# Two-tile ring slots with 16 KB DMA rows, and PE expanding two tiles together, in a covariance-attention kernel

## What was changed

The ring becomes 12 slots of 2 MB: one slot holds the same channel block of two neighbouring tiles. One transfer moves one slot, 16 KB for each partition. Only the loads of the last two tiles of the last image, and the stores that go out from SP in the last image, remain transfers of one tile with 8 KB rows. A slot can be loaded again once the store of both tiles has landed. PE expands in the order (a, k=0), (b, k=0), (a, k=1), (b, k=1) for tiles a and b = a+1, with the projections, `theta` and moments of two tiles placed between them; VectorE, ScalarE and GpSimd follow this order. VectorE now adds the second half of every odd tile, in place of the second half of every block 0, so that each engine's number of adds stays the same. Near the end of an image `theta` of the last two tiles is interleaved with the first projections in a new function. The last image keeps its order of single tiles. The total size of the ring and the arithmetic are the same.

```diff
@@ -26,13 +26,31 @@
     PAIR = 2 * CHUNK
     HALVES = TILE // PAIR
 
-    UNITS = TILES * KB
-    SLOTS = 24
+    WIDE = 2 * TILE
+    UNITS = TILES // 2 * KB
+    SLOTS = 12
 
     LAG = 2
     LAST = TILES - 1
     LAST_IMAGE = IMAGES - 1
-    assert KB == 2 and HALVES == 2
+    assert KB == 2 and HALVES == 2 and LAG == 2
+
+
+    def single_load(image, n):
+        return image == LAST_IMAGE and n >= TILES - 2
+
+    def single_store(image, n):
+        return image == LAST_IMAGE
+
+
+
+    def expands(image):
+        if image == LAST_IMAGE:
+            return [(image, n, k) for n in range(TILES) for k in range(KB)]
+        return [(image, n + i, k) for n in range(0, TILES, 2) for k in range(KB) for i in range(2)]
+
+    ORDER = [step for image in range(IMAGES) for step in expands(image)]
+    PLACE = {step: i for i, step in enumerate(ORDER)}
 
 
 
@@ -40,39 +58,51 @@
         if half == 0:
             return True
         if image < LAST_IMAGE:
-            return k == 0
+            return n % 2 == 1
         return n == 0 and k == 0 or n == LAST and k == 1
 
 
     FREE = 1
     MADE = {}
     dve_made = act_made = FREE
-    for image in range(IMAGES):
-        for n in range(TILES):
-            for k in range(KB):
-                for half in range(HALVES):
-                    if by_vector(image, n, k, half):
-                        dve_made += 1
-                    else:
-                        act_made += 1
-                    MADE[image, n, k, half] = dve_made if by_vector(image, n, k, half) else act_made
+    for image, n, k in ORDER:
+        for half in range(HALVES):
+            if by_vector(image, n, k, half):
+                dve_made += 1
+            else:
+                act_made += 1
+            MADE[image, n, k, half] = dve_made if by_vector(image, n, k, half) else act_made
 
     def tiles(image, n):
         return image * TILES + n
 
     def units(image, n, k):
-        return tiles(image, n) * KB + k
+        return tiles(image, n) // 2 * KB + k
 
     def slot(image, n, k):
         return units(image, n, k) % SLOTS
 
 
-    def marks(image, n, k):
-        return 16 * (units(image, n, k) // SLOTS + 1)
-
-
     def unit(u):
-        return u // UNITS, u % UNITS // KB, u % KB
+        return u // UNITS, u % UNITS // KB * 2, u % KB
+
+
+
+    WHOLE = 2
+
+    def counted(single):
+        marks, table = {}, {}
+        for u in range(IMAGES * UNITS):
+            image, n, k = unit(u)
+            for i in range(2):
+                part = i if single(image, n) else WHOLE
+                key = part, u % SLOTS
+                if part != WHOLE or i == 0:
+                    marks[key] = marks.get(key, 0) + 16
+                table[image, n + i, k] = *key, marks[key]
+        return table
+
+    LOADED, STORED = counted(single_load), counted(single_store)
 
     SOFTMAX_SCALE = 1.0 / (M * float(IC) ** 0.5)
...
@@ -88,7 +118,7 @@
             return ctx.enter_context(nc.semaphore(name))
 
 
-        ring = sb("ring", [P, SLOTS, TILE])
+        ring = sb("ring", [P, SLOTS, WIDE])
         y_sb = sb("y_sb", [P, 2, CHUNK])
         t_sb = sb("t_sb", [P, CHUNK])
         GROUPS = CHUNK // P
...
@@ -125,9 +155,10 @@
         ps_col = ps_s[0:IC, 196:197]
         ps_v = ps_s[:, 256:256 + C]
 
-        x_loaded = [sem(f"x_loaded{s}") for s in range(SLOTS)]
-        stored = [sem(f"stored{s}") for s in range(SLOTS)]
-        last_stored = [sem(f"last_stored{u}") for u in range(UNITS)]
+        x_loaded = {key: sem(f"x_loaded{key[0]}_{key[1]}") for key in sorted({(p, s) for p, s, _ in LOADED.values()})}
+        stored = {key: sem(f"stored{key[0]}_{key[1]}")
+                  for key in sorted({STORED[step][:2] for step in ORDER if step[0] < LAST_IMAGE})}
+        last_stored = [sem(f"last_stored{u}") for u in range(TILES * KB)]
         weights_loaded = sem("weights_loaded")
         zeroed = sem("zeroed")
...
@@ -153,14 +184,24 @@
         DVE_STEPS = 4
 
 
+        def tile_of(image, n, k):
+            return ring[:, slot(image, n, k), bass.ts(n % 2, TILE)]
+
+        def wide_of(image, n, k):
+            return ring[:, slot(image, n, k)]
+
+
+
         def spare(n):
-            return (IMAGES * UNITS + n) % SLOTS
+            return LAST_IMAGE - 1, TILES // 2 + n // 4 * 2, n // 2 % 2
 
         def shift_of(image, n, k):
-            return ring[:, spare(n), bass.ts(k, PAIR)] if image == LAST_IMAGE else shift[:]
+            if image < LAST_IMAGE:
+                return shift[:]
+            return ring[:, slot(*spare(n)), n % 2 * TILE + k * PAIR:n % 2 * TILE + (k + 1) * PAIR]
 
         def block_of(image, n, k, half):
-            return ring[:, slot(image, n, k), bass.ts(half, PAIR)]
+            return tile_of(image, n, k)[:, bass.ts(half, PAIR)]
 
         block = ctx.enter_context(nc.Block())
...
@@ -168,13 +209,20 @@
         def _(sp):
             def load(u):
                 image, n, k = unit(u)
-                s = slot(image, n, k)
-                sp.dma_start(ring[:, s], x_blocks[image, :, k, bass.ts(n, TILE)]).then_inc(x_loaded[s], 16)
+                if single_load(image, n):
+                    for i in range(2):
+                        part, s, _ = LOADED[image, n + i, k]
+                        sp.dma_start(tile_of(image, n + i, k), x_blocks[image, :, k, bass.ts(n + i, TILE)])\
+                            .then_inc(x_loaded[part, s], 16)
+                else:
+                    part, s, _ = LOADED[image, n, k]
+                    sp.dma_start(wide_of(image, n, k), x_blocks[image, :, k, bass.ts(n // 2, WIDE)])\
+                        .then_inc(x_loaded[part, s], 16)
 
             def store_last(n, k):
                 sp.wait_ge(out_added, MADE[LAST_IMAGE, n, k, 0])
                 sp.wait_ge(out_added if by_vector(LAST_IMAGE, n, k, 1) else shift_added, MADE[LAST_IMAGE, n, k, 1])
-                sp.dma_start(out_blocks[LAST_IMAGE, :, k, bass.ts(n, TILE)], ring[:, slot(LAST_IMAGE, n, k)])\
+                sp.dma_start(out_blocks[LAST_IMAGE, :, k, bass.ts(n, TILE)], tile_of(LAST_IMAGE, n, k))\
                     .then_inc(last_stored[n * KB + k], 16)
 
             for u in range(SLOTS):
...
@@ -182,30 +230,45 @@
             for u in range(IMAGES * UNITS - SLOTS):
 
                 image, n, k = unit(u)
-                sp.wait_ge(stored[slot(image, n, k)], marks(image, n, k))
+                for i in range(2 if single_store(image, n) else 1):
+                    part, s, marks = STORED[image, n + i, k]
+                    sp.wait_ge(stored[part, s], marks)
                 load(u + SLOTS)
 
             for n in range(TILES):
                 for k in range(KB):
                     store_last(n, k)
-            for s in range(SLOTS):
-                sp.wait_ge(stored[s], 16 * ((LAST_IMAGE * UNITS - 1 - s) // SLOTS + 1))
-            for u in range(UNITS):
+            for key in stored:
+                sp.wait_ge(stored[key], max(STORED[step][2] for step in ORDER
+                                            if step[0] < LAST_IMAGE and STORED[step][:2] == key))
+            for u in range(TILES * KB):
                 sp.wait_ge(last_stored[u], 16)
 
         @block.gpsimd
         def _(pool):
             def add_shift(image, n, k):
-                made = MADE[image, n, k, 1]
                 x_of = block_of(image, n, k, 1)
-                pool.wait_ge(wy_copied, made)
+                pool.wait_ge(wy_copied, MADE[image, n, k, 1])
                 pool.tensor_tensor(x_of, x_of, shift_of(image, n, k), ALU.add).then_inc(shift_added, 1)
 
+            def made(image, n, k):
+                for half in range(HALVES):
+                    pool.wait_ge(out_added if by_vector(image, n, k, half) else shift_added, MADE[image, n, k, half])
+
             def store(image, n, k):
-                s = slot(image, n, k)
-                pool.wait_ge(out_added, MADE[image, n, k, 0])
-                pool.wait_ge(out_added if by_vector(image, n, k, 1) else shift_added, MADE[image, n, k, 1])
-                pool.dma_start(out_blocks[image, :, k, bass.ts(n, TILE)], ring[:, s]).then_inc(stored[s], 16)
+
+                if single_store(image, n):
+                    for i in range(2):
+                        part, s, _ = STORED[image, n + i, k]
+                        made(image, n + i, k)
+                        pool.dma_start(out_blocks[image, :, k, bass.ts(n + i, TILE)], tile_of(image, n + i, k))\
+                            .then_inc(stored[part, s], 16)
+                else:
+                    part, s, _ = STORED[image, n, k]
+                    for i in range(2):
+                        made(image, n + i, k)
+                    pool.dma_start(out_blocks[image, :, k, bass.ts(n // 2, WIDE)], wide_of(image, n, k))\
+                        .then_inc(stored[part, s], 16)
 
             pool.memset(ident[:], 0.0).then_inc(zeroed, 1)
...
@@ -213,25 +276,28 @@
```

(106 more changed lines are left out.)

## What the kernel has to compute

```python
g_x = einsum('ic,bcm->bim', g_w, xf) + g_b
t = einsum('ic,bcm->bim', theta_w, xf) + theta_b
mu = mean(t, axis=-1)
sigma = einsum('bim,bjm->bij', t, t) / m - mu[:, :, None] * mu[:, None, :]
attn = softmax(sigma / sqrt(ic), axis=-1)
y = einsum('bij,bjm->bim', attn, g_x)
w_y = einsum('ci,bim->bcm', w_w, y) + w_b
out = w_y + xf
```

## The kernel as it stood

| | |
|---|---|
| median of 3 runs | 1293.44 us (1290.04 to 1295.39) |
| profiled execution, its time / its span | 1289.75 us / 1288.0 us |
| busy: PE, DVE, POOL, ACT | 1048.5 (81%), 575.9 (45%), 450.2 (35%), 332.1 us (26%) |
| DMA busy share, in tenths, of 40 slices | 9 in all but the last two (6 and 9) |
| bytes over HBM | 268.57 MB read, 268.44 MB written, 417 GB/s over the span |
| loads from SP | 256 of 1024 KB, 11.3 us median from issue to landing |
| stores from GpSimd | 240 of 1024 KB, 32.3 us median |
| stores from SP (last image) | 16 of 1024 KB, 5.1 us median |

### Profiler output for the unedited kernel

The page is one execution under the profiler, slowest core; times in us unless marked ns, Lnnn a source line. Parts: engine busy times, 40 slices in busy tenths (PEclk is TensorE's granted clock), DMA queues, the critical chain, the costliest instruction groups (busy, mean ns, idle before and its releaser), DMA issues.

```text
span 1288.0 us, 17448 instructions
## 1 busy us (share of the span) xinstructions
PE 1048.5 (81%) x7392; PEld 358.4 (28%) x7392; DVE 575.9 (45%) x605; ACT 332.1 (26%) x456; POOL 450.2 (35%) x381
## 2 busy tenths in 40 slices
PE   5898978879688796877969779698796977969775
PEld 1332323323222232222323223222232222322221
DVE  1363635526264362543626436254362643626434
ACT  1232322213122231222313223122131322313233
POOL 0152533415244151442514415144151442514337
PEclk9999999979999898999989989889898988989988
DMA  9999999999999999999999999999999999999969
GB/s 392 421 417 425 426 426 427 426 427 425 426 426 426 426 426 426 426 426 416 423 426 424 427 403 426 426 409 426 416 422 425 421 425 416 415 426 420 425 283 392
DMA packets 73997, 538.14 MB, mean 418 GB/s; under 512 B 8224, under 2 KB 8384, under 8 KB 8384
## 3 DMA queue, kind: packets, MB, share of 16 engines
q1 hardware_dynamic: 39168, 285.23, 53.1%
q0 software_dynamic: 34560, 251.67, 46.5%
q10 hardware_dynamic: 192, 0.13, 0.0%
HBM read 268.57 MB, written 268.44 MB: 417 GB/s over the span
## 4 chain that ended last, share of the span: by engine, by line
DMA 49%; PE 35%; DVE 7%; ACT 3%; POOL 3%; issue 2%; SPq 1%; DVEq 0%; POOLq 0%
DMA out_dram<-ring 34%; DMA ring<-in_x_dram 15%; PE ps_out L272 14%; PE ps_y L253 11%; PE ps_t L236 5%; DVE ring L416 5%; PE ps_s L243 4%; POOL ring L202 3%; ACT shift L352 1%; PE ps_s L285 1%; SPq L172 1%; DVE tT L408 1%; ACT t_sb L335 1%; PE ps_s L279 1%; ACT t_sb L364 1%
## 5 line engine op out<-in xcount | busy, mean ns | idle before, releaser
L416 DVE SCALAR_TENSOR_TENSOR ring<-ps_out,weights_sb,ring 128x1024 f32<-128x1024 f32 x378 | 471.0, 1273 | 198.4 <-PE ps_out L272 197.2
L272 PE MATMUL ps_out<-y_sb,v_sb 32*128 32x512 f32 x2048 | 360.3, 649 | 49.1 <-DVE ring L416 38.5
L236 PE MATMUL ps_t<-ring,weights_sb 128*32 128x512 f32 x2048 | 270.4, 634 | 119.1 <-DMA ring<-in_x_dram 111.3
L208 POOL DMA_DIRECT2D out_dram<-ring x240 | 132.9, 554 | 628.8 <-DVE ring L416 566.4
L202 POOL TENSOR_TENSOR ring<-ring,shift 128x1024 f32<-128x1024 f32 x120 | 282.7, 2355 | 167.6 <-ACT shift L352 167.6
L408 DVE STREAM_TRANSPOSE tT<-t_sb 128x512 f32<-128x512 f32 x128 | 91.2, 713 | 456.6 <-ACT t_sb L335 430.3
L253 PE MATMUL ps_y<-ring,weights_sb 128*32 128x512 f32 x2048 | 284.1, 668 | 0.0
L352 ACT ACTIVATE shift<-ps_out,weights_sb 128x1024 f32<-128x1024 f32 x120 | 133.8, 1115 | 527.9 <-PE ps_out L272 527.9
L243 PE MATMUL ps_s<-tT 128*128 128x129 f32 x1024 | 155.1, 296 | 41.8 <-DVE tT L408 41.6
L272 PEld LDWEIGHTS ps_out<-y_sb,v_sb 32*128 32x128 f32 x2048 | 107.3, 186 | 248.7 <-issue 104.7
L243 PEld LDWEIGHTS ps_s<-tT 128*128 128x128 f32 x1024 | 130.3, 199 | 164.1 <-DVE tT L408 107.3
(11 more groups left out here) (25 smaller groups left out, 51.0 us busy)
## 6 DMA issues: line engine op xcount, KB each, us to landing
ring<-in_x_dram SPq DMA_DIRECT2D x256, 1024.0 KB, 11.3
out_dram<-ring POOLq DMA_DIRECT2D x240, 1024.0 KB, 32.3
out_dram<-ring SPq DMA_DIRECT2D x16, 1024.0 KB, 5.1
weights_sb<-in_weights_dram ACTq DMA_DIRECT2D x1, 98.0 KB, 5.2
w_sb<-in_w_wT_dram ACTq DMA_DIRECT2D x1, 32.0 KB, 5.7
```

Of the source, the lines that this page charges most:

```text
L208: pool.dma_start(out_blocks[image, :, k, bass.ts(n, TILE)], ring[:, s]).then_inc(stored[s], 16)
L236: mm = pe.matmul(ps_t[q * IC:(q + 1) * IC, :], theta_sb[:, k, :], chunk(image, n, k, q), start=(k == 0), stop=(k == KB - 1))
L272: mm = pe.matmul(ps_out[:, half, c, :], v_sb[rows, bass.ts(k, P)], y_sb[rows, n % 2, :], start=True, stop=True)
L416: dve.scalar_tensor_tensor(out=x_of, in0=ps_out[:, half, :, :], scalar=w_bias[:, k:k + 1], in1=x_of, op0=ALU.add, op1=ALU.add).then_inc(ou ...
```

## On the chip

New time over old: 1.0111, so slower.

The changed kernel took 1306.68 us (median of 4 runs, 1302.41 to 1312.74) beside 1294.41 us of the kernel before: a ratio of 1.0111, 95% interval [1.0068, 1.0154]. It is slower by about 1.1%. Its profiled execution has a span of 1300.2 us, 12.2 us more than before.

The account below looks back on a forecast made before the run. The prediction took the DMA engines to bound the kernel where the change acts (share 1.01, 425 GB/s). Its terms were 1293 - 12 + 3 = 1284 us, with the likeliest case put at 1283 us, range 1268 to 1299 us.

Parts of the forecast that it names:

- The engines lose a fixed part of every 8 KB row, so rows of 16 KB give back about 1%, 12 us: In the 1220 us ahead of the last image's end phase: half the rows and small packets go, 1%, -12 us.
- Pairing tiles on PE costs nothing in the middle, since the backlog of stores absorbs it: In the middle, PE's schedule has slack: stores queue 32.47 us from issue to landing, so later issue costs nothing.
- At the end the last loads wait in pairs, which costs 3 us: At the end, the last four loads wait in pairs for 2 MB stores: up to 5 us, 3 counted.
- The strongest way to the other side: No row cost; gaps of a third of a microsecond in 15 images, 5 us at end: 1303 us; slower by over 0.5%: 0.15.

## Afterwards

### Why the prediction was wrong

The prediction was 1283 us, faster by 0.8%; the kernel became slower by 1.1%. The main cause is two things, each of about half a per cent: PE's waits for VectorE, which come with expanding two tiles together (0.65% with that order alone), and the last loads, whose rows of 8 KB shared the DMA engines with stores in rows of 16 KB (0.5%, from 1.0111 to 1.0058 when they were lengthened). The steps of the prediction, each in bold in a few words:

**The engines lose a fixed part of every 8 KB row, so rows of 16 KB give back about 1%, 12 us.** The faster rate is there, the gain is not. Loads alone rose from 421 to 429 GB/s and the best slices of the program from 426 or 427 GB/s to between 429 and 431 GB/s, about 1%. But over the middle of the program, 80 to 1228 us, the mean rate was 423 GB/s before and 424 GB/s after, since short dips stand behind the attention of many images. For one of them, the rows of after and then of before:

```profile
216.00:232.00 16.00, 12.56 (x68) 2.99 (x64) 8.80 (x7) 4.05 (x5) 5.83 (x4) 0.74 1.00 398
```

```profile
216.00:232.00 16.00, 16.00 (x134) 5.42 (x136) 9.46 (x9) 6.46 (x9) 7.68 (x8) 1.00 1.01 424
```

**Pairing tiles on PE costs nothing in the middle, since the backlog of stores absorbs it.** This step failed: the term was put at nothing. With the new order of PE alone, and all transfers of 1 MB in rows of 8 KB as before, the kernel took 1.0065 [1.0038, 1.0091] of the time before. Two tiles expanded back to back make PE wait for VectorE to empty the banks: 149.1 us over the program in place of 38.5 us in the changed kernel, 149.8 us with the order alone. The room in PE's schedule was the time it stood waiting for loads, 111.3 us before; 15.2 us of it are left. So PE's round of an image is now about as long as that of the DMA engines: PE's share of the chain that ended last rose from 35% to 57%. The time now follows the granted clock: with that order alone the runs at 0.928 to 0.935 took 1292.61 to 1299.00 us, those at 0.915 to 0.917 took 1303.07 to 1306.71 us. With the projections and `theta` then moved between the two expansions, the wait of this kernel with 1 MB transfers fell to 103 us, the ratio to 1.0025 [1.0011, 1.0039], and a run at 0.916 took 1297.44 us. The 19% in which PE was not busy were read as room; what had to be read was what PE waited for in them. Time spent waiting for the DMA was room, and the new waits for VectorE used it up.

**At the end the last loads wait in pairs, which costs 3 us.** Right in place, far too small: the last load landed 12.5 us later. The main reason is not the pair but the length of the rows. The last four loads kept rows of 8 KB and met stores with rows of 16 KB. While both queues had work, the 16 engines took as many packets of one as of the other (383 and 383 between 1220 and 1240 us), so the stores got 5.65 MB and the loads 2.87 MB; in the kernel before, with rows of 8 KB in both, 733 and 729 packets were 5.34 and 5.32 MB. The last load, which the attention and the whole last expansion wait for, needed 25.79 us in place of 11.08 us, and when it had landed few stores were left: the engines moved 84 GB/s from 1240 to 1260 us. With those loads in rows of 16 KB, still in pairs and nothing else changed, the last load took 15.53 us and the kernel 1.0058 [1.0029, 1.0087] of the time before. The Trainium skill, page "DMA: Bandwidth & Descriptors", section "Queues, rings and completion order", says that each DMA engine goes round the queues that have work and switches from one to the next only between packets. By that page such a packet is a group of descriptors, and not the single row that the profile counts. The trace agrees as to the turns, by its counts of 383 and 383; how many rows make a turn no run here shows.

**The start** was not in the prediction, and played no part in the time. The first store leaves 8.7 us later (66.5 against 57.8 us) and the engines stand at 250 GB/s from 58 to 80 us where they had 412. Yet with transfers of 1 MB for the first image, which closed most of that hole, the ratio was 1.0120 [1.0092, 1.0147], no better than the change.

The strongest way to the other side that the prediction named, 1303 us through gaps at the attentions and a later end, came within 4 us of the measured 1306.68 us. It had the places right, but the mechanisms in them (PE's wait for VectorE, turns by rows) were not in it, so the closeness of its number is in part luck.

How the two halves add up depends on the clock. In the profiled execution of the change, at 0.929, the last load was even issued 2 us earlier than before, and the end alone made the 12.2 us; with the last loads lengthened, an execution at the same clock was 7.9 us shorter. At 0.915 to 0.918 lengthening them was worth about 2 to 3 us, most likely because PE set the time there. The two shares of half a per cent are averages over such executions.

The 2 MB slots with rows of equal length come out even under the paired order (1.0058 with them, 1.0065 without); under the old order of one tile at a time they cost 2.1%. A likely reason, not tested by itself, is that the store of a first block then waits for the next tile.

What stays open: how the remaining 0.6% divides, since the two repairs were not run together; what brings the lower clock; and why stores of 1 MB beside loads of 2 MB (1.0113) win nothing, though the last loads and the stores beside them had rows of equal length there. The trace of that kernel places the loss, but does not explain it: beside the kernel with the last loads lengthened its span is 8.8 us longer and PE is busy for 8.9 us longer (1053.8 against 1044.9 us), with the same waits for VectorE. Its three slowest runs, 1304.42 to 1304.67 us, had a granted clock of 0.926 to 0.931, so a low clock does not account for it.

### What to carry to other kernels

When two queues share the DMA engines, the longer rows take the larger part: give the transfers on the critical path, here the loads at the end of the work, rows at least as long as those they run beside. Before an engine with 80% busy is called free, look at what it waits for in the rest: only the time that it waits for the bottleneck is room (111.3 us here), and new waits on another engine use it up (110.6 us here). Ask whether a new order puts the producer and the consumer of one buffer back to back. A hole in the DMA's busy share is worth something only if the chain passes through it; the one at the start looked the most like a loss and was none.

### What the runs showed of the hardware

- Rows of unequal length in two busy queues split the engines by number of packets: 383 and 383 packets, 5.65 MB of stores and 2.87 MB of loads, in 20 us. With rows of 8 KB in both, 733 and 729 packets were 5.34 and 5.32 MB in 25 us; with loads in rows of 16 KB beside stores in rows of 8 KB, 188 and 186 packets were 2.80 and 1.37 MB in 10 us. With loads of 8 KB rows beside stores of 16 KB rows through the whole program, the kernel took 3.9% longer than before, of which the order of PE that it also had costs 0.65% by itself.
- Doubling the row from 8 to 16 KB, and the transfer from 1 to 2 MB with it, raised the rate of loads alone from 421 to 429 GB/s.
- PE's clock was granted lower after its pauses: in the change, behind the attention (603 to 607 us, PE busy for 2.35 of the 4 us), the stretch from 607 to 617 us ran at a granted clock of 0.50, the lower of the two levels (1.2 of 2.4 GHz), and the same 16 projection matmuls that take 1.92 us elsewhere took 3.64 us there.
